# A fourth set of gathered rows for the second product of a recurrent and expert layer, and a later load of its second tile

## What was changed

The gathered sets become four; the fourth lies where constants of the earlier stages lay. Its first request comes after the first product's last stores. Rows of tile 1, which were loaded in three pieces while the first product was still ending, are loaded as two whole halves behind the last piece of tile 0 and the three broadcast vectors, like those of the later tiles.

```diff
+NU = 4
+    assert at_["c"] >= OFF_C + 8 * KB
-    xu = [place("xu%d" % b, [128, D], F32, OFF_XT + 48 * KB + 8 * KB * b) for b in range(3)]
-    xnu = [place("xnu%d" % b, [128, D], BF16, OFF_XT + 52 * KB + 8 * KB * b) for b in range(3)]
-    yu = [place("yu%d" % b, [128, D], BF16, OFF_XT + 54 * KB + 8 * KB * b) for b in range(3)]
+    off_u = [OFF_XT + 48 * KB + 8 * KB * b for b in range(3)] + [OFF_C]
+    xu = [place("xu%d" % b, [128, D], F32, off_u[b]) for b in range(NU)]
+    xnu = [place("xnu%d" % b, [128, D], BF16, off_u[b] + 4 * KB) for b in range(NU)]
+    yu = [place("yu%d" % b, [128, D], BF16, off_u[b] + 6 * KB) for b in range(NU)]
...
                         sy.dma_start(out=it[0][1][:, 0:12 * TT], in_=inter[0, :, 16:28, :]).then_inc(d_it[0][1], 16)
-                        free = g_of(SL - 1, CH - 1, 5)
-                        sy.wait_ge(w_R[free % NWB], nth(free, NWB))
-                        sy.dma_start(out=it[1][0][:, :], in_=inter[1, :, 0:16, :]).then_inc(d_it[1][0], 16)
-                        free = g_of(SL - 1, CH - 1, 7)
-                        sy.wait_ge(w_R[free % NWB], nth(free, NWB))
-                        sy.dma_start(out=it[1][1][:, 0:12 * TT], in_=inter[1, :, 16:28, :]).then_inc(d_it[1][1], 16)
...
-                sy.dma_start(out=it[1][1][:, 12 * TT:16 * TT], in_=inter[1, :, 28:32, :]).then_inc(d_it[1][1], 16)
-                for t in range(2, NT):
+                for t in range(1, NT):
                     for h in range(2):
-                        sy.wait_ge(u_R, 4 * (t - 1))
+                        if t >= 2:
+                            sy.wait_ge(u_R, 4 * (t - 1))
                         sy.dma_start(out=it[t % 2][h][:, :], in_=inter[t, :, 16 * h:16 * h + 16, :]).then_inc(d_it[t % 2][h], 16)
...
                 def gather_unit(n):
-                    b = n % 3
-                    if n >= 3:
-                        g.wait_ge(v_o, n - 2)
+                    b = n % NU
+                    if n >= NU:
+                        g.wait_ge(v_o, n - NU + 1)
...
                 def unit(n):
-                    b = n % 3
-                    g.wait_ge(d_gu[b], 48 * (n // 3 + 1))
+                    b = n % NU
+                    g.wait_ge(d_gu[b], 48 * (n // NU + 1))
...
                     g.wait_ge(d_st[r], stored(r, IC))
+                gather_unit(3)
                 unit(0)
                 unit(1)
                 for n in range(NB):
                     if n + 2 < NB:
                         unit(n + 2)
                     scatter(n)
-                    if n + 3 < NB:
-                        gather_unit(n + 3)
+                    if n + NU < NB:
+                        gather_unit(n + NU)
```

More of the change, by code:

```diff
@@ L240, in build_core @@
         d_it = [[sem("d_itA0"), sem("d_itB0")], [sem("d_itA1"), sem("d_itB1")]]
-        d_gu = [sem("d_gu%d" % i) for i in range(3)]
+        d_gu = [sem("d_gu%d" % i) for i in range(NU)]
         d_out = [sem("d_out0"), sem("d_out1")]
@@ L746, in _ @@
                         for h in range(2):
-                            te.wait_ge(d_it[t % 2][h], 16 * (t // 2 + 1 + h))
+                            te.wait_ge(d_it[t % 2][h], 16 * (t // 2 + 1) + (16 if (t % 2 == 0 and h == 1) else 0))
                     te.wait_ge(v_uF, u - 3)
@@ L1252, in back @@
                     v.wait_ge(g_su, n + 1)
-                    v.tensor_tensor(yu[n % 3][:, :], yu[n % 3][:, :], gz[b][:, :], OP.mult)
+                    v.tensor_tensor(yu[n % NU][:, :], yu[n % NU][:, :], gz[b][:, :], OP.mult)
                     v.drain()
-                    v.tensor_tensor(zv[b][:, :], xu[n % 3][:, :], yu[n % 3][:, :], OP.add).then_inc(v_o, 1)
+                    v.tensor_tensor(zv[b][:, :], xu[n % NU][:, :], yu[n % NU][:, :], OP.add).then_inc(v_o, 1)
                 for n in range(NB):
```

## What the kernel has to compute

```python
xn = layernorm(x)                                  # rows of 1024
# recurrent part
f = max(sigmoid(rms(xn) @ w_forget.T), 0.9);  v = rms(xn) @ w_input.T;  o = sigmoid(rms(xn) @ w_output.T)
h = f * h + (1 - f) * v                            # scan over 2048 steps, 8 heads of 128 x 128
s = xn + o * h.sum(-1)
# expert part: each row goes to one of 4 experts
e = argmax(xn @ W_router)
inter = gelu(xn @ W1[e] + b1[e])                   # first product, 1024 -> 4096
y = layer_norm(inter @ Wo + bo + xn)               # second product, 4096 -> 1024
out = x + s * silu(y)
```

## Baseline

| | before |
|---|---|
| median of 3 runs | 1591.59 us (1578.42 to 1642.41) |
| the profiled execution's own time | 1571.01 us |
| its span on the slowest core | 1569.4 us |
| PE busy over the span | 1371.8 us (87%) |
| POOL busy over the span | 447.8 us (29%) |
| PE clock granted, 1200 to 1300 us | 0.93 |
| PE busy, 1200 to 1300 us | 89.72 us |
| DMA moved, 1040 to 1060 us | 210 GB/s |
| DMA moved, 1060 to 1090 us | 197 GB/s |
| last store of `inter` in the chain, from 1029.97 us | 24.93 us |
| TensorE's wait for `itB` ahead of 1062.13 us | 3.35 us |

### One profiled run, no edit

One profiled execution on the slowest core, in us unless ns is written; L12 is line 12 of the kernel. 1 busy time (PEld: TensorE's weight loads), 2 busy tenths in 40 slices (PEclk: granted clock), 3 DMA queues, 4 the chain that ended last, 5 costly groups with the idle time before them and its releaser, 6 DMA issues.

```text
span 1569.4 us, 28474 instructions; the slowest of 8 cores (1537.2 to 1569.4 us)
## 1 busy us (share of the span) xinstructions
PE 1371.8 (87%) x8148; PEld 742.8 (47%) x8148; DVE 530.8 (34%) x872; ACT 646.3 (41%) x1062; POOL 447.8 (29%) x386
## 2 busy tenths in 40 slices
PE   2878999987888499999999999999999989889950
PEld 2434445534565266666666666644444434334420
DVE  2376877788220000000000000001643535435554
ACT  4577797532553144444444444410322222212222
POOL 2001111325341001010110100023554646456664
PEclk9999999998898699999999999999999989999985
DMA  9633343453569927482929456496455354453332
GB/s 175 176 81 108 95 131 125 92 97 102 145 105 151 153 70 133 102 156 62 182 60 217 98 119 145 111 249 210 147 201 200 112 197 131 178 188 121 113 111 98
DMA packets 113401, 213.73 MB, mean 136 GB/s; under 512 B 6376, under 2 KB 80240, under 8 KB 111216
## 3 DMA queue, kind: packets, MB, share of 16 engines
q0 software_dynamic: 59904, 109.60, 33.9%
q1 hardware_dynamic: 53360, 102.31, 20.6%
HBM read 193.02 MB, written 67.11 MB: 166 GB/s over the span
## 4 chain that ended last, share of the span: by engine, by line
PE 49%; DMA 20%; POOL 11%; issue 8%; DVE 6%; ACT 4%; DVEq 2%; ACTq 1%; POOLq 0%; SPq 0%; another core or an unknown queue 0%
PE bank L689 35%; DMA xu<-x,idx_u 12%; PE bank L601 8%; POOL yu L469 4%; DMA w<-w 3%; POOL yu L460 3%; POOL out L473 2%; POOL xnu L459 2%; PE bank L727 2%; DMA inter<-st 2%; ACT junk L784 2%; DVE s_sb L958 2%; DMA x_a<-x 1%; PE bank L669 1%; DMA x_b<-x 1%
## 5 line engine op out<-in xcount | busy, mean ns | idle before, releaser
L689 PE MATMUL bank<-xT,w 128*128 128x374 bf16 x3584 | 581.1, 324 | 33.0 <-DMA w<-w 27.2
L689 PEld LDWEIGHTS bank<-xT,w 128*128 x3584 | 351.7, 98 | 250.7 <-issue 42.0
L765 ACT ACTIVATE st<-bank,b1sel 128x374 f32 x448 | 256.8, 573 | 347.8 <-PE bank L689 343.6
L1226 DVE TENSOR_TENSOR yv<-bank,xnb 128x512 f32<-128x512 f32 x64 | 41.2, 686 | 781.0 <-PE bank L727 609.6
L727 PE MATMUL bank<-wo_sb,itA 128*128 128x512 bf16 x1024 | 234.3, 389 | 27.0 <-DVEq L1228 25.1
L727 PE MATMUL bank<-wo_sb,itB 128*128 128x512 bf16 x1024 | 227.4, 381 | 3.4 <-DMA itB<-inter 3.4
L727 PEld LDWEIGHTS bank<-wo_sb,itA 128*128 128x128 bf16 x1024 | 101.8, 100 | 155.5 <-issue 40.9
L413 POOL DMA_DIRECT2D w<-w x64 | 47.7, 779 | 397.4 <-PE bank L689 375.9
L727 PEld LDWEIGHTS bank<-wo_sb,itB 128*128 128x128 bf16 x1024 | 100.6, 98 | 125.6 <-issue 6.2
L896 ACT ACT_TABLE_LOAD x32 | 41.1, 1283 | 262.5 <-DVEq L1236 262.5
L398 POOL TENSOR_SCALAR f_sb<-f_sb 128x512 f32<-128x512 f32 x64 | 51.0, 796 | 302.2 <-ACT f_sb L829 302.0
(11 more groups left out here) (171 smaller groups left out, 1127.2 us busy)
## 6 DMA issues: line engine op xcount, KB each, us to landing
w<-w POOLq DMA_DIRECT2D x64, 512.0 KB, 21.8
inter<-st SPq DMA_DIRECT2D x32, 1024.0 KB, 10.2
itA<-inter SPq DMA_DIRECT2D x8, 2048.0 KB, 9.7
itB<-inter SPq DMA_DIRECT2D x6, 2048.0 KB, 14.7
x_a<-x SPq DMA_DIRECT2D x4, 2048.0 KB, 13.2
xnr<-xn SPq DMA_DIRECT2D x8, 1024.0 KB, 7.3
x_b<-x SPq DMA_DIRECT2D x4, 2048.0 KB, 12.9
ysr<-ytm SPq DMA_DIRECT2D x16, 512.0 KB, 6.0
```

The lines of the kernel that those rows point to most:

```text
L689: ins = te.matmul(bank[W1BANKS[n % NWB]][:, 0:SW], w1k[s % 2][k][:, bass.ds(v, 128)], xT[:, (j * KC + k) * XS:(j * KC + k) * XS + SW], sta ...
L765: ins = sc.activation(st[row(c)][:, bass.ds(v, SW)], bank[W1BANKS[n % NWB]][:, 0:SW], AF.Gelu, bias=b1sel[:, j * IC + c:j * IC + c + 1])
L1226: v.tensor_tensor(yv[b][:, half * TT:(half + 1) * TT], bank[2 * (n % 4) + half][:, :], xnb[b][:, half * TT:(half + 1) * TT], OP.add)
```

## Measured

Run time went down by 5.5%.

The changed kernel took 0.9454 of the time before (95% interval 0.9355 to 0.9554): 1498.24 us in the profiled execution, against 1571.01 us before. The median of its three runs, 1683.03 us, is no measure of the change, because in two of them the cores of one die ran at a visibly lower granted clock; the ratio leaves such executions out. The span of the slowest core fell by 72.7 us, from 1569.4 to 1496.7 us.

The account below looks back on a forecast made before the run. From 1105 us GpSimd and its gathers bounded the kernel; with a fourth set TensorE would: 1091.95 us plus 387 us ends at 1479 us, with the tail a span near 1498 us. Predicted time 1510 us, range 1488 to 1535.

Parts of the forecast that it names:

- The main cause: GpSimd's chain from 1105 us: landing of gathered rows exposed, 5.4 us per turn; a fourth set requests them one turn ahead.
- GpSimd's own turn: GpSimd's scatter, gather issues and adds without the wait for rows: about 14.81 - 5.4 = 9.4 us a turn.
- TensorE becomes the limit: TensorE from 1091.95 us: 28 units at 13.81 us at the full clock take 387 us, ending at 1479 us.
- The tail: After TensorE: 14.3 us from first DVE eviction to scatter's issue, 5.5 us from last scatter's issue to the span's end.
- The later load of the second tile: Frees DMA before 1055 us, but puts 4 MB into 1057 to 1092 us; counted 0 us, give or take 8.
- The size of the whole: Whole kernel: span ends near 1498 us instead of 1569, a gain of about 71 us; predicted time 1510 us.

## Looking back

### Why the prediction was right

**The main cause.** Before, GpSimd asked for the rows of a unit at the end of one turn and needed them at the start of the next, so that their landing stood in every turn (from one scatter to the next). The last two of the 31 turns have no gather any more; the other 29 took 15.43 us on average, 5.43 us of it the wait for rows, where TensorE needs 13.81 us a unit. The fourth set lets the request go out a turn earlier, the landing is hidden, and TensorE sets the pace. The runs show it from both sides: with the fourth set alone, and the second tile loaded as early as before, the kernel took 0.9547 of the time before (0.9492 to 0.9602); with the same four sets but the request at its old place it took 1.0036 (0.9987 to 1.0085), and GpSimd's wait for rows was 195.3 us, as before (190.3 us), instead of the 24.5 us of the whole change.

The average hides where the loss arose. Of the 29 turns, 24 took 13.5 to 15.2 us, 14.1 us on average and hardly more than TensorE's unit. The other five took 20.7 to 22.5 us: their rows of x were asked for within 6 us of the request for a tile's two halves. These five hold 40.7 of the 47.0 us by which the 29 turns exceed TensorE's pace, and each of TensorE's four waits ended within 1 us of the end of one of them. One such turn in the chain of waits before (start us, us, what); TensorE's wait of 7.29 us ended at 1348.87 us, as this turn did:

```profile
1327.05 1.01 POOL out L473
...
1331.46 13.52 DMA xu<-x,idx_u
...
1349.54 1.01 POOL out L473
```

The earlier request hides both kinds of landing. Whether keeping the gathers clear of the tile's loads, with three sets, would have given most of the gain too was not tried.

**GpSimd's own turn.** Forecast: 9.4 us without the landing, as the average of all 31 turns (14.81 us) less the wait of the turns with a gather (5.4 us). The two averages are over different turns; the 29 turns give 10.0 us. Measured after: 9.3 us in most turns (11.99 us from scatter to scatter less 2.67 us of waiting for VectorE). That the forecast lies so near is luck, but either figure is far under 13.81 us, so nothing hung on it.

**TensorE becomes the limit.** Forecast: 28 units at 13.81 us, 387 us. Measured: 386.9 us on seven of eight cores (389.7 us on the other), at a granted clock of 1.00 from 1200 to 1400 us.

**The tail.** Forecast: about 20 us from the end of TensorE, read from the first unit's way through VectorE to its scatter (14.3 us) and from the last scatter to the end (5.5 us). Measured: 19.6 us, against 56.6 us before. The reader should note how the gain was counted. TensorE's waits in this stage were only 24.8 us in four; adding 8.5 us for the slow half units behind them (9.42, 9.32, 9.31 and 8.75 us instead of 7.07 us) makes 33.3 us. Counting TensorE's lost time alone would thus have forecast less than half of the 72.7 us. The rest was hidden behind its end: TensorE could run up to four units ahead of the engines that really set the pace, and what it gained by that had to be waited for after its last product. The forecast took the end from a sum over the new limit plus its tail, and so had both.

**The later load of the second tile.** Forecast: 0 us, give or take 8. With the later load alone the kernel took 1.0031 of the time before (0.9999 to 1.0063), some 5 us more if anything. It did free the DMA as read: the last store of `inter` was followed by the next request after 14.8 us (1026.95 to 1041.72 us) instead of 25.2 us, and TensorE's wait for the second half of tile 0 (3.35 us before) is gone. But the DMA now carries 4 MB more just then, and two other waits came in its place. (The forecast priced these 4 MB at the 197 to 210 GB/s seen before; from 1060 to 1090 us after, the DMA moved 322 GB/s.) Timeline after, first SyncE, then GpSimd and TensorE (start us, us, engine, line, what, idle before and its cause):

```profile
1026.95 0.36 SPq L342 DMA_DIRECT2D inter<-st  x1
...
1041.72 0.33 SPq L358 DMA_DIRECT2D itB<-inter  x1
...
1065.12 0.95 POOL L456 DMA_INDIRECT xnu<-xnr,idx_u  x1 [24.36 <-DMA bet_rep<-bet]
...
1081.05 8.75 PE L725 MATMUL bank<-wo_sb,itB 128*128 128x512 bf16 x32 [4.53 <-DMA wo_sb<-wo]
```

GpSimd's wait of 24.4 us stands ahead of the request for the fourth set; on this core it is not on TensorE's way, since VectorE's first reading of the banks came as soon as TensorE was done; on core 7 that reading had to wait for the first gathered rows, and TensorE 3.48 us for it. But the last weights of the second product now land last, and TensorE waits 4.5 us for them. The other runs show the same exchange: in the three kernels with the early load TensorE waited for the half of tile 0 on 17 of 24 cores, in the three with the later load for the weights on 23 of 24. From the last product of the first stage to the first unit of tile 1 the mean over the cores was 62.3, 64.5 and 63.8 us with the early load and 65.9, 65.0 and 63.4 us with the later one: the wait moved, and whether it grew is not told by so few runs.

**The size of the whole.** Forecast: a span near 1498 us. Measured: 1496.7 us. From the first unit of tile 1 on this is the mechanism: 406.5 us, where the forecast's terms (387, 14.3 and 5.5 us) add up to 407. That the start of that unit came within 2 us is luck, since it hangs on the earlier stages and on which core is slowest: it was at 1091.95 us on the slowest core before, at 1090.15 us after, and at 1104.8 us when the whole change was measured again, where the slowest core's span was 1511.6 us. The time of 1510 us was meant for the median, which before lay 20 us above the profiled execution; the ratio of 0.9454 turns 1591.59 us into 1504.7 us. That, the profiled execution's 1498.24 us and the 1513.10 to 1522.38 us of the whole change measured again all lie inside the range of 1488 to 1535 us.

### What to carry to other kernels

Where several buffers rotate, count the lead of the request, not the buffers: a set that is asked for only after the previous turn's last step has its landing in the turn, however many others there are. Look at the turns one by one before taking their average: here five of 29, beside other loads, made most of the lag. When such a turn is longer than that of the engine behind it, expect the gain in two places, the gaps in that engine's work and the queue of finished work at the end; sum the new limit and its tail rather than the idle time. A transfer moved out of one engine's way lands in front of another's when the DMA is busy in both places, so look at what else must land in the new window.

### What the runs showed of the hardware that was not expected

VectorE's product of y and the gate (L1251, bf16, 128 x 1024) took 0.69 us in all of its 32 runs before, and up to 4.36 us after. First before, then after (min/median/max in ns):

```profile
L1253 DVE TENSOR_TENSOR yu<-yu,gz x32: 691/691/693, 1102.0 to 1561.1; 128x1024 bf16<-128x1024 bf16 x32
```

```profile
L1251 DVE TENSOR_TENSOR yu<-yu,gz x32: 691/3109/4356, 1101.9 to 1488.0; 128x1024 bf16<-128x1024 bf16 x32
```

The timeline of after shows what it runs beside:

```profile
1232.11 2.15 POOL L465 TENSOR_TENSOR xnb<-xnu,bo_rep 128x1024 f32<-128x1024 bf16 x1
...
1232.54 4.35 DVE L1251 TENSOR_TENSOR yu<-yu,gz 128x1024 bf16<-128x1024 bf16 x1 [0.26 <-issue]
...
1234.21 2.12 POOL L466 TENSOR_TENSOR yu<-yu,xnu 128x1024 bf16<-128x1024 bf16 x1
...
1236.96 1.23 DVE L1253 TENSOR_TENSOR zv<-xu,yu 128x1024 f32<-128x1024 f32 x1
```

It began 0.43 us after the first of GpSimd's two adds and ended at 1236.89 us, 0.56 us after the second (1236.33 us): it stood through both. Of its 32 runs after, 19 ran beside both adds of a turn; 17 of these ended some 0.56 us after the second add, and two 0.54 us after the first, whereupon the second add took 2.57 us instead of some 2.12 us. Two that had started ahead of an add took 0.69 us. Before, none of the 32 ran beside an add; 28 fell beside GpSimd's scatter and gather issues, which cost them nothing. In all the 32 took 87.4 us instead of 22.1 us, and that is most of the rise in VectorE's busy time from 530.8 to 608.3 us. The Trainium skill, page "SBUF — State Buffer", section "Who interferes with whom", says that a VectorE instruction with two SBUF inputs contends with a GpSimd instruction that reads SBUF, and that the one that starts second blocks until the other is done; the trace agrees, with 4.35 us against 0.69 us, and the wait mostly lasted over two adds in a row. The delay costs nothing yet: VectorE's turn in such a stretch is 12.0 us (its reading of the banks starts at 1106.82 and again at 1118.84 us), under TensorE's 13.81 us. Without it the turn was 8.35 us (1098.48 to 1106.83 us in the kernel before), so two thirds of VectorE's slack are used up by where its product falls.

TensorE's clock was lower behind the waits that the change removed. Stretches of the kernel before ahead of and behind the wait of 7.67 us that ended at 1283.81 us (columns as above):

```profile
1262.00:1276.00 14.00, 14.00 (x66) 6.22 (x64) 4.13 (x7) 1.49 (x2) 4.56 (x4) 1.00 0.91 354
1284.00:1288.00 4.00, 4.00 (x10) 1.37 (x9) 3.39 (x7) 1.49 (x2) 3.30 (x4) 0.50 0.41 147
1288.00:1292.00 4.00, 4.00 (x19) 1.79 (x18) 2.57 (x3) 1.25 (x1) 1.76 (x2) 0.92 0.68 166
1293.00:1300.00 7.00, 7.00 (x35) 3.16 (x33) 3.60 (x7) 0.91 (x2) 5.93 (x4) 1.00 0.06 26
```

Behind the wait the granted clock was 0.50, the lower of the two levels (1.2 of 2.4 GHz), for 4 us, and it was back at 1.00 from 1293 us on. Each of the three long waits of some 7 us so cost another 2.2 to 2.4 us in the half unit behind it.
